# Reordering value projections in the batch loop of a transformer and expert kernel

## The chip, the cores and the metric

The kernel runs on one core of one Trainium2 chip, in float32. The metric is the device time of one execution in microseconds. A core has TensorE (PE, matrix products; its weight loads appear as PEld), VectorE (DVE), ScalarE (ACT), GpSimd (POOL) and SyncE (SP, which issues transfers). Each engine works through its own instructions in the order in which they were written, and semaphores hold an instruction back until others have finished.

## The reference

Sixteen sequences `x` of 112 tokens and 256 features pass through two layers. Layer 0 is the one that the change touches:

```
h1 = adaln(x)                 # layernorm, times (1 + scale), plus shift
x  = mha(h1, h1) + x          # self-attention, 16 heads of 64, inner width 1024
h2 = adaln(x)
x  = mha(h2, context) + x     # cross-attention, context of 375 rows
h3 = adaln(x)
x  = (a * gelu(gate)) @ w2 + b2 + x    # a, gate = split(h3 @ w1 + b1)
```

After it come a layer of 64 experts with 8 chosen per token, then in layer 1 attention of 112 latents over 375 context rows and themselves, and 8 experts with one chosen per token. The result is the residual stream, 16 x 112 x 256.

## The kernel before

The weights of layer 0's attention stay in SBUF for the whole stage. One sequence is one batch; `batch(b, begin, last)` exists once on each engine and is called for batch 0, in a hardware loop for batches 1 to 14, and for batch 15. All four lists must agree: what TensorE computes into a PSUM bank, ScalarE or VectorE copies out.

Work is handed over by counting. TensorE has four banks `psG`. Banks 0 and 1 belong to jobs that ScalarE copies (`bank_for_act`, semaphores `act_full` and `act_evac`), 2 and 3 to jobs of VectorE (`bank_for_dve`, `dve_full` and `dve_evac`). A new job waits until the job two before it is copied out. During self-attention banks 1 and 3 hold scores, so only banks 0 and 2 are used (`only_act`, `only_dve`, written `alone` on the reader's side), and a job waits for the one before it. The readers call `filled`, which waits for the next job of their own. The order of all work is the order in which the code is written; there is no planner.

The context values of cross-attention, `values2(c)` for three chunks of 125 rows, are 125 x 1024 each: side 0 (512 columns, copied by ScalarE, line 1477) and side 1 (copied by VectorE, line 1821). Each side is 2 matrix products, 4 records of line 895. They don't depend on the batch's own activations, so they are placed between steps of self-attention and of the norm.

Self-attention handles the 16 heads in four units `u` of four heads. Per unit: scores (line 805), maximum over keys on VectorE (`self_max`), exponentials on ScalarE (`self_exps`, line 1430), a transpose on TensorE (`self_turn`, line 817, into a bank of `psT`), a copy of it on VectorE (`self_copy`, line 1782), and a sum over keys on VectorE (`self_sum`, line 1763). `self_outputs(g)` (line 827) multiplies the values with the transposed probabilities of units 2g and 2g + 1; it waits for both of their copies:

```
def self_outputs(g):
    pe.wait_ge(copied_dve, cd.now() + 2 * g + 2)
```

`self_invert(g)` takes reciprocals of the sums of one half of the heads (line 1768) and spreads them over 64 columns each (line 1741). `spread_half(g)` on TensorE transposes that into the layout of the outputs (line 796) and waits for it; ScalarE copies the result (line 1424), and `scaled_outputs` on VectorE multiplies it with the outputs into `oT` (line 1756). `project_out` (line 905) waits for each half of `oT`.

Then VectorE adds the residual, normalises into `hn2` (ends with line 1699), TensorE transposes it (`transpose_h`, line 911), ScalarE applies scale and shift while copying (`affine`, line 1466), and TensorE projects the queries (`project_T`, line 883) once that copy has finished. `transpose_h(hn1)` does the same for the next batch's first norm. `tile_T`, `tile_logits` and `tile_ranks` are small steps of the routing for the tokens of the batch before.

Of the kernel before, what the change touches and what calls it, by code (L numbers as in the profile page):

```python
# [91 lines left out]
def build(nc, a, out, stop=None):  # L92
    with ExitStack() as ctx:
# [656 lines left out]
        def _(pe):  # L750
# [41 lines left out]
            def spread_half(spread, g, bank):  # L792

                pe.wait_ge(rinv_ready, sums.next())
                for p in range(4):
                    mm = nc.tensor.transpose(bank[:, p * T:(p + 1) * T],  # L796
                                             spread[:, 8 * g + 2 * p:8 * g + 2 * p + 2, :].rearrange("t h d -> t (h d)"),
                                             ident[0:T, 0:T])
                mm.then_inc(scale_full, 1)
# [11 lines left out]
            def self_turn(u):  # L811

                pe.wait_ge(probs_ready, unit.now() + u + 1)
                if u >= 2:
                    pe.wait_ge(copied_dve, cd.now() + u - 1)
                for j in range(4):
                    mm = nc.tensor.transpose(psT[0:T, u % 2, j * T:(j + 1) * T], probs[:, u, j * T:(j + 1) * T],
                                             ident[0:T, 0:T])
                mm.then_inc(probsT_ready, 1)
# [109 lines left out]
            def values2(c, alone=False, sides=(0, 1)):  # L929
                if 0 in sides:  # L930
                    values(wv2, 0, ctxT, c * SC, SC, 0, only_act() if alone else bank_for_act()).then_inc(act_full, 1)
                if 1 in sides:
                    values(wv2, 0, ctxT, c * SC, SC, 1, only_dve() if alone else bank_for_dve()).then_inc(dve_full, 1)
# [55 lines left out]
            def self_attention():  # L989

                before_a, before_d = act.now(), dve.now()
                keys2(4, True)
                pe.wait_ge(act_evac, before_a)
                pe.wait_ge(dve_evac, before_d)
                self_scores(0)
                keys2(5, True)
                keys2(6, True)
                keys2(7, True)
                self_turn(0)
                self_turn(1)  # L1000
                self_scores(1)
                pe.wait_ge(w_in["v2"], 16)
                values2(0, True, (0,))
                self_outputs(0)
                self_turn(2)
                spread_half(spreadA, 0, psG[:, 1, :])
                self_turn(3)
                values2(0, True, (1,))
                self_outputs(1)
                spread_half(spreadA, 1, psT[:, 1, :])  # L1010
                unit.next(4)
                cd.next(4)

            def batch(b, begin, last):
                self_attention()
                if not begin:
                    tile_T(b - 1)
                pe.wait_ge(w_in["o1"], 16)
                project_out(wo1, oT, IC)
                if not begin:  # L1020
                    tile_logits(b - 1)
                values2(1)
                values2(2, sides=(0,))
                pe.wait_ge(hn2_ready, 2 * b + 1)
                transpose_h(hn2)
                hT2_done = act.now()
                values2(2, sides=(1,))
                if not last:
                    pe.wait_ge(hn1_ready, b + 2)
                    transpose_h(hn1)  # L1030
                pe.wait_ge(w_in["q2"], 16)
                pe.wait_ge(act_evac, hT2_done)
                project_T(wq2, hT2, 0, 4, bank_for_act()).then_inc(act_full, 1)
                project_T(wq2, hT2, 512, 4, bank_for_dve()).then_inc(dve_full, 1)
                if not begin:
                    tile_ranks(b - 1)
                banks = held(0, 1)
                if not begin:
                    banks["T"] = (S0.ranks_read, b)
                attention(qT2, kT2, v2, S, SC, spreadA, banks, None if last else lambda side: half_qk(wq1, "q1", side))  # L1040
                if not last:
                    for side in range(2):
                        half_qk(wk1, "k1", side)
                pe.wait_ge(w_in["o2"], 16)
                project_out(wo2, oT, IC)
                if not last:
                    val1()
                    pe.wait_ge(ctx_in, 16 * b + 32)
                    keys2(0)
                    keys2(1)  # L1050
                pe.wait_ge(hn2_ready, 2 * b + 2)
                transpose_h(hn2)
                hT2_done = act.now()
                if not last:
                    keys2(2)
                pe.wait_ge(act_evac, hT2_done)
                pe.wait_ge(w_in["f1"], 16)
                for half in range(2):
                    project_T(fw1, hT2, DFF + 512 * half, 4, bank_for_act()).then_inc(act_full, 1)
                    project_T(fw1, hT2, 512 * half, 4, bank_for_dve()).then_inc(dve_full, 1)  # L1060
                uT_done = dve.now()
                if not last:
                    keys2(3)
                pe.wait_ge(w_in["f2"], 16)
                pe.wait_ge(dve_evac, uT_done)
                project_out(fw2, uT, FC, False)
# [347 lines left out]
        def _(act):  # L1414
# [11 lines left out]
            def self_exps(u):  # L1426

                act.wait_ge(max_ready, unit.now() + u + 1)
                for j, h in enumerate(HEADS1[u]):
                    e = nc.scalar.activation(probs[:, u, j * T:(j + 1) * T], psG[0:T, 1 + 2 * (u % 2), j * T:(j + 1) * T],  # L1430
                                             ACT.Exp, bias=nmax[:, h:h + 1])
                e.then_inc(probs_ready, 1)
# [42 lines left out]
            def values2(c, alone=False):  # L1475
                bank = filled(alone)
                nc.scalar.activation(v2[0:SC, c, 0:512], bank[0:SC, :], ACT.Copy).then_inc(act_evac, 1)
# [18 lines left out]
            def batch(b, begin, last):  # L1496
                keys2(4, True)
                self_exps(0)
                keys2(6, True)
                self_exps(1)  # L1500
                self_exps(2)
                self_exps(3)
                values2(0, True)
                unit.next(4)
                spread_half(0, psG[:, 1, :])
                spread_half(1, psT[:, 1, :])
                if not begin:
                    tile_scores(b - 1)
                values2(1)
                values2(2)  # L1510
                affine(hT2, 1, b)
                if not last:
                    affine(hT1, 0, b + 1)
                copy4(qT2[:, 0:4, :], QSCALE)
                attention(S, SC)
                if not last:
                    copy4(qT1[:, 0:4, :], QSCALE)
                    copy4(kT1[:, 0:4, :])
                    val1()
                    keys2(0)  # L1520
                affine(hT2, 2, b)
                if not last:
                    keys2(2)
                for half in range(2):
                    bank = filled()
                    for j in range(4):
                        f = 4 * half + j
                        e = nc.scalar.activation(gel[:, f, :], bank[:, j * T:(j + 1) * T], ACT.Gelu,
                                                 bias=cols[:, FB + FC + f:FB + FC + f + 1])
                    e.then_inc(act_evac, 1)  # L1530

            batch(0, True, False)
            with act.Fori(1, B - 1) as b:
                jobs.enter(b - 1, ACT_JOBS)
# [141 lines left out]
        def _(dve):  # L1676
# [102 lines left out]
            def self_copy(u):  # L1779

                dve.wait_ge(probsT_ready, unit.now() + u + 1)
                nc.vector.tensor_copy(probsT[0:T, u // 2, u % 2, :], psT[0:T, u % 2, 0:4 * T]).then_inc(copied_dve, 1)
# [36 lines left out]
            def values2(c, alone=False):  # L1819
                bank = filled(alone)  # L1820
                nc.vector.tensor_copy(v2[0:SC, c, 512:1024], bank[0:SC, :]).then_inc(dve_evac, 1)
# [75 lines left out]
            def batch(b, begin, last):  # L1897
# [13 lines left out]
                chain(self_sum(1))  # L1911
                self_invert(0)
                self_copy(2)
                self_sum(2)
                self_copy(3)
                chain(self_sum(3))
                self_invert(1)
                values2(0, True)
                unit.next(4)
                scaled_outputs()  # L1920
                if not begin:
# [502 lines left out]
```

## Time and profile before

| | |
|---|---|
| median of 3 runs | 3016.74 us (3013.97 to 3017.06) |
| the profiled execution, its own time | 3016.74 us |
| its span in the profile | 3015.0 us |
| TensorE busy | 2805.8 us, 93% |
| VectorE busy | 1519.9 us, 50% |
| ScalarE busy | 1047.2 us, 35% |
| GpSimd busy | 905.7 us, 30% |
| chain that ended last, by engine | PE 85%, DVE 5%, issue 5%, DMA 2% |

Busy shares are averages over stages with different limits. The batch loop of layer 0 fills the time from about 60 to about 1390 us. The chain is followed back from the last instruction; "issue" is time in which an engine waited for nothing that the profile shows. In the rows below a row of the timeline stands for neighbouring instructions of one line, with start, time from the first start to the last end, the names that it writes and reads, and how often (x); in brackets is the idle time ahead of it and what ended it. The ends of matmuls are modelled, and successive groups overlap by a little.

### The profile page before, as it was taken

The page shows a single profiled execution, that of the slowest core. Times are in us where ns is not written, and L with a number is a line of the kernel's source. Part 1 is how long each engine was busy: PE and PEld are TensorE (multiplying, and loading weights), DVE is VectorE, ACT ScalarE, POOL GpSimd, SP SyncE. Part 2 cuts the span into 40 slices and gives each one's busy share as a digit, 9 for nine tenths or more (in the row PEclk, how much of TensorE's full clock was granted, in tenths as well). Part 3 has the DMA queues.
Part 4 walks back from the last instruction along what each step waited for, and adds up shares of the span by engine and source line. Part 5 has one row for each costly group of instructions (what it writes and reads, how often), then busy time and mean ns, then how long its engine had stood idle before and what let it go on. Part 6 is the DMA issues. An engine that isn't in the chain of part 4 may idle for free.

```text
span 3015.0 us, 58447 instructions
## 1 busy us (share of the span) xinstructions
PE 2805.8 (93%) x17275; PEld 1929.8 (64%) x17276; DVE 1519.9 (50%) x4444; ACT 1047.2 (35%) x2721; POOL 905.7 (30%) x1782
## 2 busy tenths in 40 slices
PE   7999999999999999986999948999999999999795
PEld 5777767667777777664788725555555656565574
DVE  4455555555455555555555524555555555554332
ACT  1433333433334333331343313443334433343121
POOL 1021222211221112213555435443443434420212
PEclk9999999999999999997999979999999999999898
DMA  6000000000000000003788831000010000100432
GB/s 218 8 6 7 7 7 7 7 7 7 7 2 7 5 7 7 7 3 118 222 257 266 144 113 33 23 19 19 19 36 20 19 19 26 30 2 3 151 131 61
DMA packets 89264, 154.75 MB, mean 51 GB/s; under 512 B 16964, under 2 KB 64720, under 8 KB 87664
## 3 DMA queue, kind: packets, MB, share of 16 engines
q1 hardware_dynamic: 39760, 85.60, 8.6%
q0 software_dynamic: 21072, 42.53, 6.1%
q10 hardware_dynamic: 28368, 25.83, 2.5%
q8 instruction: 32, 0.52, 0.1%
q14 instruction: 32, 0.26, 0.0%
HBM read 121.93 MB, written 31.98 MB: 51 GB/s over the span
## 4 chain that ended last, share of the span: by engine, by line
PE 85%; DVE 5%; issue 5%; DMA 2%; POOL 1%; ACT 1%; DVEq 0%; POOLq 0%; ACTq 0%
PE psG L895 13%; PE psG L889 13%; PE psG L883 12%; PE psG L905 8%; PE psT L856 7%; PE psO L869 7%; PE psG L841 6%; PE psG L1221 5%; PE psG L1298 2%; PE psO L1313 2%; PE psO L1233 2%; PE psG L1212 1%; DVE nmax L1792 1%; PE psG L805 1%; PE psT L796 1%
## 5 line engine op out<-in xcount | busy, mean ns | idle before, releaser
L895 PE MATMUL psG<-W,ctxT 128*125 128x512 f32 (+2 forms) x896 | 406.7, 597 | 0.0
L1441 ACT ACTIVATE probs<-psG,nmax 112x375 f32<-112x375 f32 (+1 forms) x512 | 317.2, 621 | 237.8 <-DVE nmax L1792 237.8
L889 PE MATMUL psG<-ctxT,W 128*128 128x375 f32 (+1 forms) x1024 | 392.7, 531 | 1.1 <-ACT ctxT L1628 1.1
L1792 DVE TENSOR_REDUCE nmax<-psG 112x1 f32<-112x375 f32 (+1 forms) x512 | 285.2, 601 | 128.6 <-PE psG L841 128.3
L856 PEld LDWEIGHTS psT<-ident,probs 112*125 112x125 f32 (+2 forms) x1792 | 203.2, 166 | 190.6 <-ACT probs L1441 146.8
L883 PE MATMUL psG<-hT,W 128*128 128x112 f32 x2560 | 308.8, 280 | 3.2 <-ACT hT L1466 3.2
L883 PEld LDWEIGHTS psG<-hT,W 128*128 128x128 f32 x2560 | 297.1, 195 | 17.5 <-ACT hT L1466 10.5
L889 PEld LDWEIGHTS psG<-ctxT,W 128*128 128x128 f32 x1024 | 190.1, 190 | 166.5 <-issue 115.1
L856 PE MATMUL psT<-ident,probs 112*125 112x112 f32 (+2 forms) x1792 | 255.6, 278 | 31.9 <-ACT probs L1441 23.6
L895 PEld LDWEIGHTS psG<-W,ctxT 128*125 128x125 f32 (+2 forms) x896 | 159.2, 186 | 173.0 <-issue 171.2
L841 PE MATMUL psG<-kT,qT 64*112 64x375 f32 (+1 forms) x1024 | 249.9, 565 | 11.3 <-ACT ctxT L1628 10.7
L869 PE MATMUL psO<-probsT,v 125*64 125x112 f32 (+2 forms) x3584 | 228.5, 266 | 0.0
L635 POOL DMA_INDIRECT kT<-normed_rows,ids x176 | 166.4, 945 | 138.1 <-PE psG L1212 135.5
L869 PEld LDWEIGHTS psO<-probsT,v 125*64 125x64 f32 (+2 forms) x3584 | 173.5, 136 | 28.6
L1221 PE MATMUL psG<-W,kT 128*128 x704 | 185.9, 386 | 0.2 <-issue 0.2
L905 PE MATMUL psG<-W,oT 128*112 128x256 f32 x768 | 174.7, 381 | 4.0 <-DVE oT L1756 3.9
L1796 DVE COPY probsT<-psT 125x336 f32<-125x336 f32 (+1 forms) x256 | 142.6, 557 | 52.0 <-PE psT L856 52.0
L905 PEld LDWEIGHTS psG<-W,oT 128*112 128x112 f32 x768 | 133.3, 177 | 40.8 <-issue 14.7
L267 POOL TENSOR_SCALAR ve<-mv 112x1 f32<-112x1 f32 x64 | 12.3, 192 | 461.8 <-DVE mv L1844 387.2
L1449 ACT ACTIVATE probsT<-psT 125x336 f32<-125x336 f32 (+1 forms) x256 | 125.4, 490 | 44.0 <-PE psT L856 43.1
L582 POOL DMA_INDIRECT slot_table<-stt,st x128 | 122.4, 957 | 53.1 <-issue 40.2
L659 POOL DMA_INDIRECT mlp<-expert_rows,st x128 | 121.2, 946 | 47.2 <-issue 34.1
(348 smaller groups left out, 4109.5 us busy)
## 6 DMA issues: line engine op xcount, KB each, us to landing
expert_rows<-kT ACTq DMA_DIRECT2D x197, 128.0 KB, 1.8
W<-in_ew SPq DMA_DIRECT2D x64, 384.0 KB, 4.6
W<-in_ew SPq DMA_DIRECT2D x8, 2048.0 KB, 8.8
ctxT<-in_ctxT SPq DMA_DIRECT2D x16, 375.0 KB, 3.1
kT<-in_ctx SPq DMA_DIRECT2D x16, 375.0 KB
W<-in_eb SPq DMA_DIRECT2D x8, 640.0 KB, 10.1
normed_rows<-hrow SPq DMA_DIRECT2D x32, 112.0 KB, 1.9
kT<-normed_rows,ids POOLq DMA_INDIRECT x197, 4.1
```

Source lines behind the costliest of these rows:

```text
L635: nc.gpsimd.indirect_dma_start(out=xg[:, j % 4, :], out_offset=None, in_=hd, in_offset=bass.IndirectOffsetOnAxis(ap=ids[:, j:j + 1], axis= ...
L841: nc.tensor.matmul(psG[0:T, bank, 0:keys], qT[DH * i:DH * i + DH, s, :], kT[DH * i:DH * i + DH, s, 0:keys], start=True, stop=True).then_in ...
L856: mm = nc.tensor.transpose(psT[0:kn, i, c * T:(c + 1) * T], probs[:, 2 * (u % 2) + i, k0:k0 + kn], ident[0:T, 0:T])
L869: mm = nc.tensor.matmul(psO[DH * i:DH * i + DH, u // 4, (u % 4) * T:(u % 4 + 1) * T], v[0:kn, c, h * DH:(h + 1) * DH], probsT[0:kn, u % 2, ...
L883: mm = nc.tensor.matmul(bank[:, j * T:(j + 1) * T], wt[:, c, n0 + j * P:n0 + (j + 1) * P], hT[:, c, :], start=(c == 0), stop=(c == DC - 1))
L889: mm = nc.tensor.matmul(bank[:, 0:n], wt[:, c, n0 + j * P:n0 + (j + 1) * P], src[:, c, 0:n], start=(c == 0), stop=(c == DC - 1))
L895: mm = nc.tensor.matmul(bank[0:kn, 0:512], src[:, c, k0:k0 + kn], wt[:, c, n0 + half * 512:n0 + (half + 1) * 512], start=(c == 0), stop=(c ...
L905: mm = nc.tensor.matmul(bank[0:T, 0:D], oT_[:, c, :], wo[:, c, :], start=(c == 0), stop=(c == n - 1))
L1221: mm = nc.tensor.matmul(psG[:, 2 + j.m2, 0:256], xT[:, j.m2, c, :], weights(c, rank), start=(c == 0), stop=(c == DC - 1))
L1441: nc.scalar.activation(probs[:, 2 * (s % 2) + i, 0:keys], psG[0:T, score_banks(s)[i], 0:keys], ACT.Exp, bias=nmax[:, h:h + 1], accum_out=r ...
L1792: nc.vector.tensor_reduce(nmax[:, 2 * s + i:2 * s + i + 1], psG[0:T, score_banks(s)[i], 0:keys], AXX, ALU.max, negate=True).then_inc(max_r ...
L1796: nc.vector.tensor_copy(probsT[0:size, (s - 1) % 2, 0, 0:nb * T], psT[0:size, 0, 0:nb * T]).then_inc(copied_dve, 1)
```

## The change

Four places change their order. No instruction is added, removed or altered.

```
TensorE, self_attention
                 self_turn(2)
                 spread_half(spreadA, 0, psG[:, 1, :])
+                values2(0, True, (1,))
                 self_turn(3)
-                values2(0, True, (1,))
                 self_outputs(1)

TensorE, batch
                 values2(1)
-                values2(2, sides=(0,))
+                values2(2)
                 pe.wait_ge(hn2_ready, 2 * b + 1)
                 transpose_h(hn2)
                 hT2_done = act.now()
-                values2(2, sides=(1,))
                 if not last:

ScalarE, batch
                 self_exps(1)
                 self_exps(2)
+                values2(0, True)
                 self_exps(3)
-                values2(0, True)

VectorE, batch
                 self_invert(0)
                 self_copy(2)
+                values2(0, True)
+                self_copy(3)
                 self_sum(2)
-                self_copy(3)
                 chain(self_sum(3))
                 self_invert(1)
-                values2(0, True)
                 unit.next(4)
                 scaled_outputs()
```

## Rows read from the trace of the kernel before

The columns of the views by stretch are: the stretch, its length, then busy time and number of instructions of PE, PEld, DVE, ACT and POOL, the granted clock of PE as a share of full speed, the share of DMA time and GB/s.

**Rows 1.** Busy time by stretch, a turn of the batch loop: columns as above.
```profile
640.00:723.00 83.00, 81.73 (x563) 58.81 (x564) 43.66 (x133) 31.81 (x90) 16.99 (x32) 1.00 0.02 6
```

**Rows 2.** Who waited for line 1756, the scaling into oT: us, times.
```profile
  PE psG L905: 3.9, 17
```

**Rows 3.** Timeline, batch at 640 us, end of self-attention: start, us, engine, operation [idle before].
```profile
639.77 1.11 ACT L1430 ACTIVATE probs<-psG,nmax 112x112 f32<-112x112 f32 x4
...
640.72 0.65 ACT L1477 ACTIVATE v<-psG 125x512 f32<-125x512 f32 x1
...
641.31 0.55 PE L796 MATMUL psG<-ident,mlp 112*128 112x112 f32 x4
...
641.51 0.62 DVE L1782 COPY probsT<-psT 112x448 f32<-112x448 f32 x1 [0.32 <-PE psT L817]
...
641.69 0.55 PE L817 MATMUL psT<-ident,probs 112*112 112x112 f32 x4
641.89 0.54 ACT L1424 ACTIVATE mlp<-psG 128x448 f32<-128x448 f32 x1 [0.53 <-PE psG L796]
...
642.08 1.89 PE L895 MATMUL psG<-W,ctxT 128*125 128x512 f32 x4
...
642.58 0.61 DVE L1782 COPY probsT<-psT 112x448 f32<-112x448 f32 x1
...
643.11 0.61 DVE L1763 TENSOR_REDUCE rsum<-probs 112x4 f32<-112x448 f32 x1
...
643.82 0.20 DVE L1768 RECIPROCAL rinv<-rsum 112x8 f32<-112x8 f32 x1
...
643.90 0.99 PE L827 MATMUL psO<-probsT,v 112*64 112x112 f32 x16
644.13 0.43 DVE L1741 COPY mlp<-rinv 112x512 f32<-112x512 f32 x1
644.47 0.68 DVE L1821 COPY v<-psG 125x512 f32<-125x512 f32 x1
...
644.82 0.60 PE L796 MATMUL psT<-ident,mlp 112*128 112x112 f32 x4
645.07 0.61 DVE L1756 TENSOR_TENSOR oT<-psO,mlp 128x448 f32<-128x448 f32 x1
...
645.83 3.68 PE L905 MATMUL psG<-W,oT 128*112 128x256 f32 x16 [0.22 <-DVE oT L1756]
```

**Rows 4.** Timeline, same batch, values and the second norm.
```profile
649.69 5.37 PE L895 MATMUL psG<-W,ctxT 128*125 128x512 f32 x12
...
653.75 0.41 DVE L1699 TENSOR_SCALAR hn<-R,mv,ry 112x256 f32<-112x256 f32 x1
...
654.90 0.36 PE L911 MATMUL psG<-ident,hn 112*128 112x112 f32 x2
...
655.09 1.89 PE L895 MATMUL psG<-W,ctxT 128*125 128x512 f32 x4
...
655.65 0.78 ACT L1466 ACTIVATE hT<-psG,aff 128x112 f32<-128x112 f32 x2
...
657.02 3.74 PE L883 MATMUL psG<-hT,W 128*128 128x112 f32 x32
```

**Rows 5.** Timeline, last batch, third norm: transposes, projection.
```profile
1354.96 0.41 PE L911 MATMUL psG<-ident,hn 112*128 112x112 f32 x2 [4.94 <-DVE hn L1699]
...
1356.30 1.41 PE L883 MATMUL psG<-hT,W 128*128 128x112 f32 x5 [0.93 <-ACT hT L1466]
```

**Rows 6.** Timeline, batch at 640 us, third norm: transposes, projection.
```profile
699.01 0.35 PE L911 MATMUL psG<-ident,hn 112*128 112x112 f32 x2
...
700.53 5.69 PE L883 MATMUL psG<-hT,W 128*128 128x112 f32 x49
```

**Rows 7.** Busy time by stretch, last batch, behind its third norm.
```profile
1356.00:1367.00 11.00, 10.20 (x64) 10.02 (x64) 1.52 (x6) 3.71 (x10) 0.00 (x0) 0.72 0.00 1
```

More of the change, by code:

```diff
@@ L1006, in self_attention @@
                 spread_half(spreadA, 0, psG[:, 1, :])
+                values2(0, True, (1,))
                 self_turn(3)
-                values2(0, True, (1,))
                 self_outputs(1)
@@ L1022, in batch @@
                 values2(1)
-                values2(2, sides=(0,))
+                values2(2)
                 pe.wait_ge(hn2_ready, 2 * b + 1)
@@ L1026, in batch @@
                 hT2_done = act.now()
-                values2(2, sides=(1,))
                 if not last:
@@ L1501, in batch @@
                 self_exps(2)
+                values2(0, True)
                 self_exps(3)
-                values2(0, True)
                 unit.next(4)
@@ L1913, in batch @@
                 self_copy(2)
+                values2(0, True)
+                self_copy(3)
                 self_sum(2)
-                self_copy(3)
                 chain(self_sum(3))
                 self_invert(1)
-                values2(0, True)
                 unit.next(4)
```

## The prediction

> **What bounds the kernel now.** I read three views in this order. First the busy time by stretch: in one turn of the batch loop (a little under 83 us) TensorE is busy for 81.73 of 83.00 us, VectorE for about half and ScalarE for less, at a granted clock of 1.00 [rows 1]. So in the loop that holds both edits TensorE's own queue is the path, and an edit is worth what it does to the gaps in that queue. Second, who waits for the scaled attention outputs `oT`: TensorE, 17 times, 3.9 us together [rows 2]. That is 0.23 each, close to the 0.22 at line 905 in the batch shown [rows 3], so it is about one such wait a batch, the gap nearest to the edits. Third, the timeline of one steady batch around each edit, to see what is late next when the order changes [rows 3, 4]. The reader is to compare, for each TensorE group, its start with the end of the operation that it needs. Times below are microseconds of that batch; the other batches repeat it.
>
> **Edit A, the tail of self-attention.** Nothing is added or removed; the same matmuls, copies and sums run in another order. On TensorE the second half of `values2(0)` (4 records of line 895) moves ahead of `self_turn(3)`. On ScalarE the copy of the first half moves ahead of `self_exps(3)`. On VectorE the copy of the second half moves from the end of the list to a place ahead of `self_copy(3)`, and `self_sum(2)` moves behind `self_copy(3)`. No DMA moves.
>
> Before, the order works because the long matmul group (642.08 to 643.90 until the next group starts, 1.82) covers VectorE's `self_copy(3)` (642.58 to 643.19), which `self_outputs(1)` at 643.90 needs, and most of the two sums, the reciprocal (643.82) and the spread (644.13 to 644.56), which `spread_half(1)` at 644.82 needs [rows 3]. After, by the same spacings:
>
> - TensorE: `spread_half(0)` still starts at 641.31. The group behind it starts 0.38 later, now line 895: 641.69, ending at 641.69 + 1.89 = 643.58. `self_turn(3)` follows at 641.69 + 1.82 = 643.51.
> - VectorE is free early (its `self_copy(2)` starts at 641.51) but the next instruction in its queue is now the `values2` copy, which waits for that matmul. The lag from a modelled end on TensorE to a reader is 0.03 (641.31 + 0.55 = 641.86, ScalarE starts at 641.89). So the copy starts at 643.61. Queued behind it are `self_copy(3)` and everything that the outputs need.
> - The copy takes 0.60 until the next start (644.47 to 645.07). `self_copy(3)`: 644.21, ending 0.61 later at 644.82. Its input is there: `self_turn(3)` ends at 643.51 + 0.55 = 644.06.
> - From the end on VectorE to TensorE's start the row shows 0.15 (645.07 + 0.61 = 645.68, matmul at 645.83). `self_outputs(1)`: 644.97 in place of 643.90, **1.07 late**, TensorE standing idle.
> - VectorE: `self_sum(2)` 0.53 after the copy (as 642.58 to 643.11), 644.74; `self_sum(3)` another 0.53, 645.27; reciprocal 0.71 later (643.11 to 643.82), 645.98; spread 0.31 later, 646.29, ending at 646.72. `spread_half(1)`: 646.87 in place of 644.82, **2.05 late**, a second idle stretch of about 1 us, as `self_outputs(1)` takes 0.92 (643.90 to 644.82).
> - The scaling of the first half of `oT` starts 0.34 after the spread (644.13 to 644.47), at 646.63, ends at 647.24, and allows `project_out` at 647.39. That would be 1.56 late, the copy of 0.60 no longer standing ahead of it. But TensorE itself needs 0.79 from `spread_half(1)` until it would be free (645.83 less the wait of 0.22, less 644.82), so 646.87 + 0.79 = 647.66: **1.83 late**. The old wait of 0.22 is gone; it is already counted. The second half of `oT` has another half of 3.68 us of matmuls as cover, against a scaling copy on ScalarE (0.54) and one multiply (0.61).
> - ScalarE: `self_exps(3)` (639.77, 1.11) ends at 640.88 now. With the copy of up to 0.65 in front it ends at 641.53, while its readers come at 643.51 (`self_turn(3)`) and 645.27 (`self_sum(3)`), and the scaling copy at 641.89 is not reached. This move costs nothing, and would cost only if TensorE came to `self_turn(3)` some 2 us earlier [rows 3].
>
> The bounds of A are 1.56 (the term set by VectorE alone) and, if each VectorE operation starts only at the end of the one before (0.68 + 0.61 + 0.61 + 0.61, then the gaps of 0.10 and 0.11 round the reciprocal), 2.07. I take 1.8: the starts in rows 3 do overlap the ends (642.58 + 0.61 = 643.19, next start 643.11). The Trainium skill's page "VectorE: DVE Perf Modes", section "The DRAIN you can't avoid", says that a next operation does not start until the pipeline of the former has emptied; by that reading of the durations A would be 2.07 and the total 4 us more. The starts in rows 3 stand against it, so the sum goes by the starts.
>
> **Edit B, the second half of `values2(2)` ahead of the wait for `hn2`.** The matmuls stand behind the transposes of `hn2` now and go ahead of them. What is gained: if TensorE waited for `hn2`, the group would fill that wait. It doesn't. `hn2` is written by 653.75 + 0.41 = 654.16, and TensorE reaches its transposes at 654.90, with no idle time in the row [rows 4]. Gain nothing; slack 0.74 before, more after.
>
> What is lost: the group covers ScalarE's affine step. Before, transposes at 654.90, values at 655.09 to 656.98, ScalarE's two activations 655.65 to 656.43, then the queries' projection at 657.02 without a wait: 2.12 from transpose to projection. After, the transposes start one values group later. Twelve records take 5.21 (649.69 to 654.90), so four take 1.74: 656.64. Only the transposes of `hn1` are left (0.2) before the wait for the affine step. The uncovered path from transpose to projection is 1.34 in the last batch's third norm, where TensorE stands waiting (1354.96 to 1356.30) [rows 5], and at most 1.52 in the steady batch's third norm, where a key group lies between (699.01 to 700.53) [rows 6]. So the projection starts at 657.98 to 658.16 in place of 657.02: **0.96 to 1.14 late**, I take 1.05. Behind that wait stands all of the rest of the queue: queries, ranks, cross-attention. VectorE's `values2(2)` copy and the context DMA that hangs on it come slightly earlier and nobody waits for them there. Nothing later gives the time back: what TensorE waits for at the head of cross-attention is computed from its own scores.
>
> **The sum.** A 1.8 and B 1.05 make 2.85 a batch, times 16 = 45.6 us. The first batch has no `tile_T` and pays a little less in A, the last has no `hn1` to transpose and pays some 0.2 more in B; I leave these against each other. The profiled execution took 3016.74 us (span 3015.0), which is also the median: 3016.7 + 45.6 = 3062.3. From the bounds, (1.56 + 0.96) x 16 = 40 to (2.07 + 1.14) x 16 = 51: 3057 to 3068.
>
> **Rivals.**
> 1. *Only A costs.* The affine step is in time after all, for instance because ScalarE starts sooner on an idle bank. For: 0.96 is a difference of three spacings. Against: 1.34 is the shortest uncovered path there is. 3016.7 + 28.8 = 3045.5.
> 2. *Only B costs.* VectorE finishes `self_copy(3)` in time. Against: its queue is in order and 0.9 us short. 3016.7 + 16.8 = 3033.5.
> 3. *Faster.* The `values2` copy no longer stands between the spread and the scaling of `oT`, so the wait of 0.22 at line 905 goes: 16 x 0.22 = 3.5 us, 3013.2. It decides if `self_copy(3)` ends before about 643.8 (I have 644.82) and B is free.
> 4. *The clock falls in the new gaps.* After 4.94 us of idle time in the last batch [rows 5] the clock was 0.72 for 11 us, and 64 matmuls of line 883 took 10.20 [rows 7], where 32 take 3.74 at full clock [rows 4], so 7.48: 2.72 us for one fall, between the levels 2.4 and 1.2 GHz. Once in each batch: 43.5 more, 3106. Against: the new gaps are near 1 us each and in this batch gaps of that kind leave the clock at 1.00 [rows 1]. The Trainium skill, "TensorE: Matmul & The Clock Gate", Part 1, has the rule that an idle array drops to half its clock, and it speaks against any edit that opens gaps. The cost lies between 0 and 43.5; I take 0, as the gaps are nearer the loop's own than the 4.94.
> 5. *No change*, a later wait absorbing both: none is seen that a faster TensorE would not also meet. 3016.7.
>
> **How the numbers follow.** Forecast 0.83, rival 1 0.06, rival 2 0.03, rival 3 0.02, rival 4 0.04, rival 5 0.02. Forecast 3062, the likeliest case. The range of 8 in 10 is the bounds' 3057 to 3068 widened on both sides by lags that may differ by 0.3 us a batch: 3050 to 3073. About 0.2% (6 us) is what a measurement can tell here. Faster 0.02, same 0.02, slower 0.96.
>
> **What would show it.** In the changed profile: `self_outputs(1)` (line 827, second group) with about 1 us of idle time ended by VectorE's `probsT`; `spread_half(1)` with another 1 us ended by `mlp` of line 1741; no wait left at `project_out`; the first `project_T` of the queries with about 1 us ended by ScalarE's `hT`; the turn of the loop near 85.8 us; VectorE idle some 1.5 us ahead of the `values2` copy. It is wrong if one of these gaps is under 0.5 us, if a key or `slots` operation of VectorE becomes late in turn, or if the clock in a turn is below 1.00.

## The result, and the profile after

The changed kernel takes 3066.86 us (3061.87 to 3068.98, 4 runs) against 3015.35 us of the kernel before on the same chip (4 runs): ratio 1.0166, 95% interval 1.015 to 1.0181, 51.5 us more. The forecast was 3062 us, 45.6 us more, with a range of 3050 to 3073. Direction, rough size and the places of the new gaps were as forecast. One part was not: about 6 us of the 51.5 come from falls of the granted clock, which the forecast set to nothing.

A turn of the batch loop is measured from the start of one scores group of line 805 to the same group of the next batch. It took 82.93 us before. Of the 15 turns of the changed kernel's profile ten take 85.71 or 85.72, four take 87.18 to 87.40, and the first, which has no routing steps, 84.09 where it took 81.45. So the gaps cost 2.78 us in a batch, 16 x 2.78 = 44.5 us, and the four long turns 1.69 + 1.64 + 1.69 + 1.47 = 6.5 us. Together 51.0.

First the stretch of one turn, with the columns of [rows 1]: 86 us, the clock at 1.00, TensorE busy for 82.13 us, so idle for 3.9 where it was idle for 1.3.

```profile
571.00:657.00 86.00, 82.13 (x570) 59.18 (x570) 43.97 (x133) 31.86 (x88) 17.15 (x32) 1.00 0.02 6
```

Next the waits of TensorE from 100 to 1300 us (who waited for whom, us in total, times, the longest). All three are new, each stands there once a batch, and each is 0.9 to 1.0 us:

```profile
PE psG L883 <- ACT hT L1465: 13.8, 14, 1.0
PE psO L827 <- DVE probsT L1781: 13.0, 14, 0.9
PE psT L796 <- DVE mlp L1740: 12.6, 14, 0.9
```

Two more waits, at the head of cross-attention (line 856 transposes its probabilities), matter further down. They are not new; in the kernel before the same stretch of time has them as

```profile
PE psT L856 <- ACT probs L1441: 9.8, 14, 0.7
PE psT L856 <- ACT probsT L1449: 4.3, 14, 0.3
```

And who waited for the scaling into `oT` (line 1755 now). Where [rows 2] had 17 waits, one is left:

```profile
  PE psG L905: 0.3, 1
```

The timeline of one steady batch, end of self-attention, answers to [rows 3]. To compare, add 66.53 us: that puts the second scores group of this batch at 637.07, where the batch of [rows 3] has it.

```profile
574.09 1.09 ACT L1429 ACTIVATE probs<-psG,nmax 112x112 f32<-112x112 f32 x4
...
574.78 0.55 PE L796 MATMUL psG<-ident,mlp 112*128 112x112 f32 x4
...
574.98 0.62 DVE L1781 COPY probsT<-psT 112x448 f32<-112x448 f32 x1 [0.32 <-PE psT L817]
...
575.16 1.89 PE L895 MATMUL psG<-W,ctxT 128*125 128x512 f32 x4
...
576.89 0.55 PE L817 MATMUL psT<-ident,probs 112*112 112x112 f32 x4
...
577.09 0.69 DVE L1820 COPY v<-psG 125x512 f32<-125x512 f32 x1 [1.49 <-PE psG L895]
577.70 0.61 DVE L1781 COPY probsT<-psT 112x448 f32<-112x448 f32 x1
578.23 1.13 DVE L1762 TENSOR_REDUCE rsum<-probs 112x4 f32<-112x448 f32 x2
...
578.37 0.99 PE L827 MATMUL psO<-probsT,v 112*64 112x112 f32 x16 [0.93 <-DVE probsT L1781]
579.47 0.20 DVE L1767 RECIPROCAL rinv<-rsum 112x8 f32<-112x8 f32 x1
579.78 0.43 DVE L1740 COPY mlp<-rinv 112x512 f32<-112x512 f32 x1
580.12 0.62 DVE L1755 TENSOR_TENSOR oT<-psO,mlp 128x448 f32<-128x448 f32 x1
...
580.26 0.60 PE L796 MATMUL psT<-ident,mlp 112*128 112x112 f32 x4 [0.90 <-DVE mlp L1740]
...
580.89 0.86 PE L905 MATMUL psG<-W,oT 128*112 128x256 f32 x3
```

The reader is to see the chain. The long product group comes first on TensorE (575.16), VectorE's copy waits for it until 577.09, `self_copy(3)` follows at 577.70, and only then can `self_outputs(1)` start (578.37, 0.93 idle). The two sums, the reciprocal and the spread stand behind that copy, and `spread_half(1)` waits for them (580.26, 0.90 idle). `project_out` follows without a wait. ScalarE's exponentials of unit 3 (574.09 to 575.18) are early for both of their readers.

The same batch at the second norm answers to [rows 4]:

```profile
584.75 7.08 PE L895 MATMUL psG<-W,ctxT 128*125 128x512 f32 x16
...
588.81 0.41 DVE L1698 TENSOR_SCALAR hn<-R,mv,ry 112x256 f32<-112x256 f32 x1
...
591.67 0.36 PE L911 MATMUL psG<-ident,hn 112*128 112x112 f32 x2
...
591.86 0.35 PE L911 MATMUL psG<-ident,norms 112*128 112x112 f32 x2
...
592.27 1.45 ACT L1465 ACTIVATE hT<-psG,aff 128x112 f32<-128x112 f32 x4 [1.47 <-PE psG L911]
...
593.20 1.00 PE L883 MATMUL psG<-hT,W 128*128 128x112 f32 x7 [0.98 <-ACT hT L1465]
```

`hn2` is ready at 589.22, TensorE comes to it at 591.67 with all 16 value records done, has 0.35 us of work left, and waits 0.98 for the affine step. (In the row of line 1465 four activations are merged: two for `hn2`, which end near 593.05, and two for `hn1`.)

Last, a long turn: line 905's sixteen products take 5.36 us here and 3.68 in [rows 3], directly behind the same two gaps as above. The mean clock of 234 to 240 us was 0.72; within it, from 236.40 to 239.70, it was 0.50, the lower of the two levels (1.2 in place of 2.4 GHz).

```profile
233.82 0.99 PE L827 MATMUL psO<-probsT,v 112*64 112x112 f32 x16 [0.93 <-DVE probsT L1781]
235.71 0.60 PE L796 MATMUL psT<-ident,mlp 112*128 112x112 f32 x4 [0.90 <-DVE mlp L1740]
...
236.34 5.36 PE L905 MATMUL psG<-W,oT 128*112 128x256 f32 x16
```

```profile
234.00:240.00 6.00, 5.10 (x31) 3.94 (x30) 2.90 (x7) 0.54 (x1) 0.00 (x0) 0.72 0.00 0
236.40:239.70 3.30, 3.30 (x10) 2.48 (x9) 0.92 (x2) 0.49 (x1) 0.00 (x0) 0.50 0.00 0
```

Three of the four long turns look like this one. In the fourth the clock falls some 21 us later in the batch, behind the two waits of line 856 that the kernel before has as well:

```profile
1288.53 1.13 PE L856 MATMUL psT<-ident,probs 112*125 112x112 f32 x6 [0.70 <-ACT probs L1440]
...
1290.79 1.45 PE L856 MATMUL psT<-ident,probs 112*125 112x112 f32 x6 [0.30 <-ACT probsT L1448]
```

```profile
1291.20:1294.40 3.20, 3.20 (x21) 2.23 (x20) 1.70 (x7) 1.68 (x6) 0.00 (x0) 0.50 0.00 0
```

### The profile page after: what moved, and what is told of

Read it like the earlier page. It is cut to its first block, busy times and chain, and to the rows that moved or that the text cites. A ratio compares the mean times of both kernels' runs of the same rounds, so it can differ in the third digit from the quotient of the medians.

```text
span 3066.9 us, 58461 instructions
## 1 busy us (share of the span) xinstructions
PE 2814.4 (92%) x17275; PEld 1934.8 (63%) x17276; DVE 1521.8 (50%) x4444; ACT 1049.2 (34%) x2721; POOL 905.2 (30%) x1782
## 4 chain that ended last, share of the span: by engine, by line
PE 85%; DVE 5%; issue 4%; DMA 2%; ACT 2%; POOL 1%; DVEq 0%; ACTq 0%; POOLq 0%
PE psG L895 14%; PE psG L889 12%; PE psG L883 12%; PE psG L905 8%; PE psT L856 7%; PE psO L869 6%; PE psG L841 6%; PE psG L1220 5%; PE psG L1297 2%; PE psO L1312 2%; PE psO L1232 2%; PE psG L1211 1%; PE psT L796 1%; DVE nmax L1791 1%; DMA kT<-normed_rows,ids 1%
## 5 line engine op out<-in xcount | busy, mean ns | idle before, releaser
L841 PE MATMUL psG<-kT,qT 64*112 64x375 f32 (+1 forms) x1024 | 250.4, 566 | 11.3 <-ACT ctxT L1627 10.8
```

What stands on the lines that cost most here:

```text
L841: nc.tensor.matmul(psG[0:T, bank, 0:keys], qT[DH * i:DH * i + DH, s, :], kT[DH * i:DH * i + DH, s, 0:keys], start=True, stop=True).then_in ...
```

## The experiments

Turns are those of the one profiled execution of each kernel. "Long turns" are those with a stretch of lowered clock inside; each is 1.4 to 1.7 us longer than its neighbours. The two columns behind their number say where in the batch that stretch begins. The differences in device time are against runs of the kernel before on the same chip (3015.35 us for the changed kernel, 3019.6 for only_a, only_b, filled_gaps and scale_then_copy, 3018.06 for the other four).

| kernel | turn, us | long turns of 16 batches | at the end of self-attention | at the head of cross-attention | device time, difference |
|---|---|---|---|---|---|
| before | 82.93 | 0 | 0 | 0 | |
| changed | 85.71 | 4 | 3 | 1 | +51.5 |
| only_a | 84.51 | 7 | 7 | 0 | +34.0 |
| only_b | 84.12 | 0 | 0 | 0 | +16.8 |
| filled_gaps | 85.70 | 0 | 0 | 0 | +42.8 |
| scale_then_copy | 82.49 | 0 | 0 | 0 | -8.7 |
| vector_order_only | 84.89 | 4 | 4 | 0 | +39.0 |
| tensor_order_only | 84.39 | 6 | 4 | 2 | +32.5 |
| both_sides_behind | 84.03 | 1 | 0 | 1 | +20.2 |
| a_first_gap_filled | 84.52 | 2 | 0 | 2 | +29.3 |

In each row 16 times the change of the turn, plus about 1.6 us for each long turn, comes within 3 us of the difference in device time. A number of long turns is that of one execution. The mean granted clock of a whole execution differs between executions of the same kernel (0.974 to 0.977 for the kernel before), so another execution can have had more of them or fewer.

### Each edit alone

**only_a** keeps the new order of self-attention and undoes edit B:

```diff
 values2(1)
-values2(2)
+values2(2, sides=(0,))
 pe.wait_ge(hn2_ready, 2 * b + 1)
 transpose_h(hn2)
 hT2_done = act.now()
+values2(2, sides=(1,))
```

> Edit A alone (the tail of self-attention on TensorE, ScalarE and VectorE; the second half of values2(2) stays behind the transposes of hn2). My theory: the two gaps ahead of self_outputs(1) and spread_half(1) make project_out about 1.74 us later in every batch, 16 x 1.74 = 28 us, and the granted clock falls to half in a few batches at these gaps, 1.5 to 1.7 us each, so 3 to 7 us more: 3046 to 3051 us. Rival one, the gaps themselves are all: 3043 to 3044, no turn of the loop longer than the others. Rival two, A and B share a wait and A alone costs nearly all: over 3055.

It took 3053.62 us, ratio 1.0115 (1.01 to 1.013), 34.0 us more. The turn is 84.51, so A's gaps cost 1.58 us and not 1.74; 16 x 1.58 = 25.3. The clock fell in seven batches, nearly every other turn and each time behind A's two gaps, 1.62 us each: 11.3 more, above the 3 to 7 expected. (25.3 and 11.3 make 36.6 in the profiled execution, against 34.0 in the medians.) So my theory holds in kind and had both parts mis-sized. Rival one (gaps only) falls. Rival two (a shared wait, A alone costs nearly all) falls by the turns: A alone has 1.58 of the 2.78. The waits are those of the changed kernel to the tenth of a us:

```profile
PE psO L827 <- DVE probsT L1782: 13.0, 14, 0.9
PE psT L796 <- DVE mlp L1741: 12.6, 14, 0.9
```

**only_b** keeps the other edit (shown against the changed kernel):

```diff
 TensorE
-values2(0, True, (1,))
 self_turn(3)
+values2(0, True, (1,))
 ScalarE
-values2(0, True)
 self_exps(3)
+values2(0, True)
 VectorE
-values2(0, True)
+self_sum(2)
 self_copy(3)
-self_sum(2)
 chain(self_sum(3))
 self_invert(1)
+values2(0, True)
```

> Edit B alone (values2(2) whole ahead of the wait for hn2; self-attention as before). My theory: the first projection of the queries waits 0.98 us for ScalarE's affine step and is 1.03 to 1.05 us later, times 16 = 17 us, with one clock fall or none: 3032 to 3034 us. Rival: the clock falls come from this gap, and B alone has three or four of them, 3037 to 3040. Second rival: the delay is absorbed at the head of cross-attention, 3015.

It took 3036.43 us, ratio 1.0057 (1.0043 to 1.0071), 16.8 us more. The turn is 84.12, so B costs 1.19 us; 16 x 1.19 = 19.0, a little above what the device times show. Nothing absorbs the delay, so the second rival falls. The profile has no fall of the clock in the loop, behind 16 gaps of up to 0.98 us, so the first rival falls for this execution. It was one of four with a mean clock of 0.976 (3034.43 to 3036.71 us); the fifth, unprofiled, had 0.973 and took 3040.93, and where its clock fell stays open.

```profile
PE psG L883 <- ACT hT L1465: 13.8, 14, 1.0
```

The turns add up: 1.58 + 1.19 = 2.77, and the changed kernel has 2.78. The falls of the clock don't: seven with A alone, none with B alone, four with both, one of them away from A's gaps.

### Which order in edit A costs

**vector_order_only**: the kernel before with VectorE's list alone changed:

```diff
 self_copy(2)
-self_sum(2)
+values2(0, True)
 self_copy(3)
+self_sum(2)
 chain(self_sum(3))
 self_invert(1)
-values2(0, True)
```

> Of edit A only VectorE's new order (copy of values2(0) ahead of self_copy(3), self_sum(2) behind it); TensorE and ScalarE as before, edit B left out. My theory: what costs in A is that self_copy(3) and both sums queue on VectorE behind a copy that waits for the long matmul group. With the group in its old place it ends 0.4 later, so self_outputs(1) starts about 1.47 us late, spread_half(1) 2.4 late and project_out 2.07 late: turn of the loop 85.0 us (82.93 before), 33 us more, and 3 to 12 us of clock falls on top. Rival, TensorE's order is the cost: the turn stays under 83.5.

3057.1 us, ratio 1.0135 (1.0118 to 1.0152), 39.0 us more; turn 84.89 and four long turns. That is 1.96 a turn in place of 2.07.

```profile
PE psO L827 <- DVE probsT L1782: 18.4, 14, 1.3
PE psT L796 <- DVE mlp L1741: 12.6, 14, 0.9
```

**tensor_order_only**: TensorE's and ScalarE's lists changed, VectorE's as before:

```diff
 TensorE
+values2(0, True, (1,))
 self_turn(3)
-values2(0, True, (1,))
 ScalarE
+values2(0, True)
 self_exps(3)
-values2(0, True)
```

> Of edit A only TensorE's and ScalarE's new order; VectorE as before, edit B left out. My theory: now nothing covers self_copy(3) (it starts at the end of self_turn(3), which comes 1.8 us later than before), so self_outputs(1) is 0.96 late, spread_half(1) 1.4 late, and project_out waits for a scaling behind the copy: 1.52 late. Turn 84.45 us, 24 us more, some clock falls (0 to 10 us) on top. Rival, VectorE's order is the whole of the cost: the turn stays near 82.9 us.

3050.53 us, ratio 1.0104 (1.0087 to 1.0121), 32.5 us more; turn 84.39 and six long turns. That is 1.46 a turn in place of 1.52.

```profile
PE psO L827 <- DVE probsT L1782: 10.0, 14, 0.7
...
PE psG L905 <- DVE oT L1756: 6.0, 14, 0.4
PE psT L796 <- DVE mlp L1741: 5.3, 14, 0.4
```

So TensorE's order alone costs nearly as much as both together (1.46 against 1.58 a turn), and VectorE's alone costs more (1.96). There are two ways to lose the same cover. With TensorE's order the product group no longer stands between `self_turn(3)` and its reader; with VectorE's order it does, but the copy that has to run under it waits for the group's end. In the second case the first gap is 1.3 us a time, the largest of all; with both orders changed the group comes 0.4 us earlier on TensorE, and the copy with it. Both rivals, which blamed one engine's list alone, fall.

### The cover behind the norm

**both_sides_behind** turns edit B round:

```diff
 TensorE
 values2(1)
-values2(2, sides=(0,))
 pe.wait_ge(hn2_ready, 2 * b + 1)
 transpose_h(hn2)
 hT2_done = act.now()
-values2(2, sides=(1,))
+values2(2)
 ScalarE
 values2(1)
-values2(2)
 affine(hT2, 1, b)
+values2(2)
```

> Edit B turned round: both halves of values2(2) behind the transposes of hn2 (ScalarE's affine step ahead of its copy too); self-attention as before. My theory: TensorE reaches the transposes at 653.17 in place of 654.90 of the batch shown, has to wait for hn2 (written at 654.16) until 654.31, and all of the 1.15 us is lost, as the affine step is covered either way: turn 84.1 us, 18 us more. Rival: the cover behind the transposes is what counts and more of it is better or neutral: turn 82.9 or less.

3038.3 us, ratio 1.0066 (1.0049 to 1.0083), 20.2 us more; turn 84.03, 1.10 more than before. The wait for the affine step is gone and one for `hn2` is there:

```profile
PE psG L911 <- DVE hn L1698: 12.6, 14, 1.2
```

So 0.74 us of slack was all that there was on that side, and the split of the kernel before (half of the group on each side) covers both waits. Rival refuted. The one long turn of this profile has its fall behind line 856's waits, and none of its 16 gaps ahead of line 911 (0.88 us in a steady batch, up to 1.2 in the first) is followed by one.

### The falls of the clock

**filled_gaps** is the changed kernel with extra work in all three gaps:

```diff
 self_turn(3)
+nc.tensor.matmul(psG[0:SC, 3, 0:512], ctxT[:, 0, 0:SC],
+                 wv2[:, 0, 0:512], start=True, stop=True)
 self_outputs(1)
+nc.tensor.matmul(psG[0:SC, 3, 0:512], ctxT[:, 0, 0:SC],
+                 wv2[:, 0, 0:512], start=True, stop=True)
 spread_half(spreadA, 1, psT[:, 1, :])
...
 pe.wait_ge(w_in["q2"], 16)
+nc.tensor.matmul(psO[0:SC, 0, 0:512], wo1[:, 0, 0:SC],
+                 wv2[:, 0, 0:512], start=True, stop=True)
 pe.wait_ge(act_evac, hT2_done)
```

> The changed kernel with one extra product of 125x512 (two records, about 0.87 us, into a free PSUM bank, never read) in each of the three gaps: ahead of self_outputs(1), ahead of spread_half(1) and ahead of the first projection of the queries. It is extra work and takes nothing away. My theory: the gaps are 0.93, 0.90 and 0.98 us long, so the products fit, each turn of the loop still takes 85.7 us, and the clock no longer falls within the loop; 5 to 7 us less than the changed kernel, so 45 us above the kernel before, about 3060. Rival: the four clock falls are not due to these gaps; then they stay and the time is the changed kernel's, 3066, or some us more where a product sticks out of its gap.

3062.39 us, ratio 1.0145 (1.013 to 1.0161), 42.8 us more. Every turn but the first is 85.70 or 85.71, and no stretch of the loop has a clock below 1.00. Forty-eight idle stretches are filled with work and not one turn gets longer, while the long turns are gone. Of TensorE's waits only those of cross-attention's head are left:

```profile
PE psT L856 <- ACT probs L1443: 9.8, 14, 0.7
PE psT L856 <- ACT probsT L1451: 4.2, 14, 0.3
```

The changed kernel, in its own session, stood 51.5 above the kernel before, so the difference is 8.7 us where four long turns make 6.5; 16 x 2.78 = 44.5 is near the 42.8 that is left. For the falls behind A's gaps the rival (falls that don't depend on these gaps) is refuted in this execution. The changed kernel's fourth fall is not settled by it: it lay behind line 856's waits, and these are still there, without a fall. Nor is every execution of filled_gaps like the profiled one: two of the four had a mean clock of 0.976 (3059.99 and 3060.46 us), the other two 0.974 (3064.32 and 3064.92).

**a_first_gap_filled** is only_a with the first of these extra products alone:

```diff
 self_turn(3)
+nc.tensor.matmul(psG[0:SC, 3, 0:512], ctxT[:, 0, 0:SC],
+                 wv2[:, 0, 0:512], start=True, stop=True)
 self_outputs(1)
```

> Edit A alone, with one extra product of 125x512 (0.87 us, never read) ahead of self_outputs(1), so that only the second of its two gaps is left. Alone, A had turns of 84.51 us and seven of them 1.62 longer with the clock at half. My theory: two gaps close together are needed for a fall; every turn is 84.51, about 3 to 11 us less than A alone. Rival: the second gap alone is enough, and as many falls remain.

3047.33 us (2 runs), ratio 1.0097 (1.0077 to 1.0118), 29.3 us more. The turn stays 84.52, and two turns are long (85.99 each), not seven and not none. The second gap is still there in every batch:

```profile
PE psT L796 <- DVE mlp L1742: 12.6, 14, 0.9
```

But neither fall is behind it. Both begin some 20 us later, behind line 856's waits; the first of them:

```profile
674.57 1.13 PE L856 MATMUL psT<-ident,probs 112*125 112x112 f32 x6 [0.70 <-ACT probs L1442]
...
676.83 1.45 PE L856 MATMUL psT<-ident,probs 112*125 112x112 f32 x6 [0.31 <-ACT probsT L1450]
```

```profile
677.20:680.50 3.30, 3.30 (x21) 2.26 (x20) 1.75 (x7) 1.72 (x6) 0.00 (x0) 0.50 0.00 0
```

So the gap of 0.90 alone was followed by no fall in 16 batches, where the two gaps of only_a had seven. The rival is refuted for this execution. The theory's first half (two gaps close together) agrees with it, its second half (every turn 84.51) missed.

Put together by place: of the 64 batches of the four profiles with at least two idle stretches at the end of self-attention (changed, only_a, vector_order_only, tensor_order_only) 18 have a fall right behind them; of the 96 batches of the other six profiles none has one there. Behind line 856's waits, which all ten kernels have, it is 6 of 160 batches, in four of the ten profiles.

### A version that beats both

**scale_then_copy** is the kernel before with VectorE's copy of `values2(0)` placed between the two scalings, since [rows 2, 3] show `project_out` waiting for the first scaling behind that copy:

```diff
-def scaled_outputs():
+def scaled_outputs(between=None):
     for g in range(2):
+        if g and between:
+            between()
         done = halves.next()
...
 self_invert(1)
-values2(0, True)
 unit.next(4)
-scaled_outputs()
+scaled_outputs(lambda: values2(0, True))
```

> The kernel before, with one VectorE instruction moved: the copy of values2(0) stands between the two scalings into oT instead of ahead of the first. My theory: the wait of 0.22 us of project_out for oT goes, since the first scaling starts about 0.60 earlier and TensorE becomes free 0.22 to 0.37 before it starts now; 16 x 0.22 to 0.37 = 3.5 to 6 us faster, 3010 to 3012. Rival: the second scaling, now behind the copy, or the bank that the copy frees later makes TensorE wait elsewhere: no difference or slower by up to 5 us.

3010.93 us (7 runs) against 3019.6, ratio 0.9974 (0.9963 to 0.9985), 8.7 us less. The turn is 82.49, 0.44 shorter, more than the 0.22 to 0.37 expected. The timeline of one batch (start, us, engine, operation):

```profile
640.66 0.43 DVE L1741 COPY mlp<-rinv 112x512 f32<-112x512 f32 x1
641.01 0.62 DVE L1758 TENSOR_TENSOR oT<-psO,mlp 128x448 f32<-128x448 f32 x1
...
641.36 0.60 PE L796 MATMUL psT<-ident,mlp 112*128 112x112 f32 x4
641.54 0.68 DVE L1823 COPY v<-psG 125x512 f32<-125x512 f32 x1
...
641.99 3.62 PE L905 MATMUL psG<-W,oT 128*112 128x256 f32 x16
...
642.57 0.62 DVE L1758 TENSOR_TENSOR oT<-psO,mlp 128x448 f32<-128x448 f32 x1 [0.35 <-ACT mlp L1424]
```

The first scaling starts at 641.01, 0.35 behind the spread; the copy (641.54) runs where VectorE waited for ScalarE anyway; and `project_out` starts 0.63 us after `spread_half(1)`, where [rows 3] has 1.01. No wait is left at line 905. The difference of 0.38 is larger than the idle time of 0.22 that the row printed; the rest of the 0.44 comes off within `project_out`.

## Why the prediction was right, and where it missed

**Bound.** TensorE's queue is the path, and a gap in it goes into the end in full: shown. In each experiment turn and device time move together, and the timelines show nothing downstream that gave time back.

**Edit A.** Each start of the working, less 66.53, against the profile: product group 575.16 (575.16 found); VectorE's copy 577.08 (577.09); `self_copy(3)` 577.68 (577.70); `self_outputs(1)` 578.44 (578.37), so 1.00 late where 1.07 was forecast; reciprocal 579.45 (579.47); spread 579.76 (579.78); `spread_half(1)` 580.34 (580.26), 1.97 late where 2.05 was forecast. The step that missed is the next: 0.79 from `spread_half(1)` until TensorE would be free. It is 0.63 (580.26 to 580.89), so `project_out` was 1.59 late and not 1.83, and A cost 1.58 a turn and not 1.8. The smaller part of the miss is the lag from VectorE's end to TensorE's start: taken as 0.15 from one row, it was 0.06 (578.31 to 578.37) and 0.05 (580.21 to 580.26). The 0.79 was 645.83 less the printed wait of 0.22. Successive matmul groups overlap in the rows, as their ends are modelled, so the idle time printed behind a group is too short by about that overlap; start to start, as for the other terms, the same path has no such error. The path by VectorE alone, the lower bound of 1.56, came out at the same start: the scaling ends at 580.74, and with a lag of 0.15 that is 580.89.

VectorE's two sums started 0.53 apart from what preceded them, as in [rows 3], and not 0.61: by the rule of the Trainium skill ("VectorE: DVE Perf Modes", "The DRAIN you can't avoid") as I had read it, with durations in place of starts, A would have been 2.07. The trace does not agree with that reading.

**Edit B.** The transposes came one value group later, as worked out: 658.20 on the old scale (658.23 from the later `project_out`, 656.49 + 1.74). From transposes to projection it took 1.53 us (591.67 to 593.20); the range given was 1.34 to 1.52, and I took a value near its middle. The steady batch's third norm, 1.52, was the nearer row: there too TensorE comes to the transposes from running matmuls, and ScalarE starts 0.60 after them (591.67 to 592.27), where it was 0.51 in the last batch, in which TensorE had stood idle. So the projection was 1.74 + 1.53 - 2.12 = 1.15 late; by the turns of only_b, B cost 1.19, and not 1.05. The claim of no wait for `hn2`, with 0.74 us of slack, is shown by both_sides_behind.

**Sum and signs.** Of what the changed profile should show, the three gaps, the missing wait at `project_out`, the turn (85.8 forecast, 85.71 found) and VectorE's 1.5 us of idle time ahead of the copy (1.49) are all there; the clock of 1.00 in every turn is not. 2.78 a turn against 2.85: 44.5 us against 45.6. That it is so near is in part luck, as the two errors (A 0.22 too dear, B 0.14 too cheap) are opposite. It is luck too that the result lies within the range in spite of the falls: the range was widened for lags and not for them.

**The clock.** Here the forecast was wrong, also by its own list of signs, which has a clock below 1.00 in a turn. It set the cost to 0 because gaps of that kind left the clock at 1.00, and gave falls a chance of 0.04, and then in every batch, at 2.72 us each. In fact there were four in 16 batches, at 1.46 to 1.69 us each, 6.5 us in all. The reason given was weak in two points. The largest gaps of the batch in [rows 1] are the 0.70 and 0.30 of line 856, while A puts 0.93 and 0.90 within 3 us. And one batch at 1.00 does not clear such gaps: in the ten profiles 6 of 160 batches have a fall behind those of line 856. The rule of the Trainium skill ("TensorE: Matmul & The Clock Gate", Part 1) that the array drops to half its clock when it has been idle therefore bears on edit A. The trace has the drop, to 0.50 from 236.40 us, though TensorE had been idle for no more than 0.93 us at a time. That A's gaps bring the falls behind them is shown by the 18 of 64 batches against 0 of 96, filled_gaps among the latter. What brings the few behind line 856, and why in none of the kernel before, stays open. So does which batch is hit: the gaps are the same in each. It is not without order, as from the fifth on every second turn of only_a is a long one.

## What to carry to other kernels

When a long matmul group is moved in the queue of the engine that bounds the kernel, ask what it covered: here a copy and two sums on one side, an affine step on the other, and the uncovered waits are paid in every turn, less only the wait that they replace. A reader's list has to be moved with it in mind that an instruction that waits for the long group holds up all that stands behind it; the profitable place for such a copy was one where its engine waits anyway. When a fall of the clock is put down to a gap, look where in the turn it begins: four of the ten profiles here had falls away from every place that was edited. Work out new starts from start-to-start spacings of rows and not from printed ends and idle times.

## What the runs showed of the hardware

Idle stretches far shorter than the 4.94 us in [rows 5] were followed by half clock in some of the batches. Right behind two stretches of about 0.9 us, 2 us apart, it was 3 of 16 (changed) and 7 of 16 (only_a); behind 1.3 and 0.9 us 4 of 16 (vector_order_only); behind 0.7, 0.4 and 0.4 us close together 4 of 16 (tensor_order_only). Behind a single one it was none of 16 each time (a_first_gap_filled, 0.90; only_b, 0.98; both_sides_behind, 0.88). Behind 0.70 and 0.30 us, which every kernel has at the head of cross-attention, it was 6 of 160. Each fall cost 1.4 to 1.7 us. All of these counts are from one execution of each kernel.
